# Gated delta-rule attention with a mixture of experts on 8 cores: routers inside the steps, four shared PSUM banks, GELU kept in PSUM, a new order of the stages

## The chip, the cores and the metric

One Trainium2 chip, all 8 cores, each with one of the eight examples (256 tokens of 256 features). The time is the device time of the slowest core in microseconds. Weights come from HBM in every launch. Nothing is exchanged between cores: the one thing that needs all examples (which experts are in use at all) is worked out by each core from all of x.

## The reference, cut to what matters

```python
xn = layernorm(x)
q, k, v = silu(causal_conv4(xn @ W_qkv.T))     # 16 key heads, 32 value heads of 128
q, k = l2norm(q), l2norm(k)                    # each key head serves two value heads
beta, decay = sigmoid(xn @ W_b.T), exp(-exp(A_log) * softplus(xn @ W_a.T + dt_bias))
for t:                                         # per value head, state 128 x 128
    state = state * decay[t]
    state = state + outer(k[t], (v[t] - k[t] @ state) * beta[t])
    o[t] = q[t] @ state
s = rms(o * silu(xn @ W_z.T)) * norm_w @ W_out.T
probs = softmax(gelu(xn @ rw1) @ rw2);  wgt, idx = top_k(probs, 2)
for e in 8 experts, k in 2 choices:
    Ye = gelu(xn @ w1[e] + b1[e]) @ w2[e] + b2[e];  Ce = gelu(b1[e]) @ w2[e] + b2[e]
    out += any(idx[:, :, k] == e) * wgt[k] * where(idx[k] == e, Ye, Ce)
return x + s * silu(out)
```

## The kernel before, in words

The kernel has two stages, `prologue` and `main_phase`, each a block of five instruction queues (SP, POOL = `gpsimd`, ACT = `scalar`, DVE = `vector`, PE = `tensor`); the second begins on all engines when the first has ended on all. Every value that must keep float32 accuracy goes through TensorE as two float16 parts, an upper ("hi") and a lower one ("lo"), in three products. Weights are loaded twice: once as float32 (`weights_raw`, 1 MB for a head or half an expert, by SP, ring of three), once cast to float16 by a DMA of POOL (`front_w_hi`, `out_w_hi`, `expert_hi`). POOL then makes the lower part of each 512 columns, raw minus hi (`low_half`, line 65), four such for a head and four for half an expert.

**Prologue.** It loads x, normalizes and transposes it (`xT_hi`, `xT_lo`), makes the decay and beta rows and columns (DVE and ACT in turn, lines 368 to 388), and runs the routers: of the core's own example, and, since the reference asks whether an expert is used by any token, of the seven others (`x_other`, lines 302, 316, 440, 447, 461), two tiles of 128 tokens at a time. The choice of two experts (`probabilities`, `softmax`, `choose`, `counts`) is a chain of small DVE instructions, each waiting for the one before. POOL splits head 0 and the first half expert meanwhile. DVE's queue has the first other x ahead of the decays.

**Steps.** `main_phase` runs over 16 items j; item j is key head j with its two value heads, and half an expert (`NE` = 8 experts, two halves each). Each engine has a hand-written list of stages, `at_lag(lag, stage, ...)`; in round s a stage works on item s - lag. The list is all there is of scheduling: an engine does its list strictly in order, and each stage waits on semaphores for its inputs (`ready`) and for its buffers to be free (`spare`, `take`). PE: `project_qk`, `project_v`, `project_z`, transposes to tokens and back, `similarities`, the inverse of a triangular matrix by doubling in two chains (`level_P`, `level_X`, levels 0 to 6), `solve`, `residual`, `correct`, `state`, `on_state`, `outputs` for two chunks of 128 tokens, `y_T`, `out`; and `hidden`, `product`, `bias_only` of the half expert. ACT has the copies out of PSUM, SiLU and GELU; DVE the convolution taps (line 1126), masks and differences; POOL the splits, `rnorm` and `y_rms` (power -0.5), `E_strict`, `identity_beta`, `A_lo`, `y_unit`.

The eight PSUM banks are b_P, b_X, b_s, expert_ps (`b_e`, in which the two halves of an expert are summed) and three `shared` ones; `bank_of` says which use lies in which, and `used_before` lists for each use whose readers it waits for. `hidden` writes a shared bank, ACT puts its GELU into the SBUF tile `hidden_gelu` (line 1043), casts it to `hidden_hi`, and DVE makes `hidden_lo` (line 1276).

POOL's list, with `head_hi` the DMA of item x.j + 2 (so head s in round s) and `head_lo` the splits of item x.j + 1 (also head s in round s):

```python
at_lag(5, rms)
at_lag(2, head_hi)
at_lag(3, A_lo)
at_lag(1, expert_hi)
at_lag(2, decays_strict)
at_lag(1, entering)
at_lag(1, head_lo, 0)
at_lag(5, y_unit)
```

It is followed by `head_lo` 1, `gated_1`, `weigh_k`, `head_lo` 2 and 3, `expert_lo` 0, and in the next round `expert_lo` 1, `unit` (rnorm), `expert_lo` 2 and 3.

Of the kernel before, what the change touches and what calls it, by code (L numbers as in the profile page):

```python
# [9 lines left out]
F16 = mybir.dt.float16  # L10
# [4 lines left out]
P = 128  # L15
H = 256
# [12 lines left out]
LAG = 5  # L29
# [5 lines left out]
FRING = 4  # L35
# [3 lines left out]
ROUTE_EXP = 3  # L39
OTHER_EXP = ROUTE_EXP + 20  # L40
COUNTED = OTHER_EXP + 18
# [26 lines left out]
def prologue(nc, A, S, NB, NHK):  # L68
# [3 lines left out]
    NPAIR = A["x"].shape[0] // N  # L72
    NTO = (NPAIR - 1) * NT
    NV = 2 * NHK
    W2 = 64
    OEARLY = 6

    with ExitStack() as c:
# [6 lines left out]
        def bank(name, shape):  # L85
# [3 lines left out]
        stats = sb("ln_stats", [P, NT + NTO, 6])  # L89
        mv = sb("ln_mean_var", [P, NT + NTO, 2])  # L90
        vare = sb("ln_var_eps", [P, NT + NTO])
        rstd = sb("ln_rstd", [P, NT + NTO])
        epst = sb("ln_eps", [P, NT + NTO])
        halft = sb("ln_minus_half", [P, NT + NTO])
        xn = sb("x_normed", [P, NT, H])
        xo = sb("x_other", [P, NTO, H])
        xoh, xol = sb("xT_other_hi", [P, 2, KH, N], F16), sb("xT_other_lo", [P, 2, KH, N], F16)
        h1 = sb("router_hidden", [P, 2, N])
# [4 lines left out]
        consts = sb("small_inputs", [P, SMALL])  # L103
        part = dict(zip(("ident", "wab", "rw1", "rw2", "rank", "dtb", "alog"),
                        np.cumsum([0, P, KH * W2, KH * P, NE, NE, 1]).tolist()))
        cut = lambda n, w: consts[:, part[n]:part[n] + w]
        wab, rw1, rw2, rank = cut("wab", KH * W2), cut("rw1", KH * P), cut("rw2", NE), cut("rank", NE)
# [3 lines left out]
        rw1h = sb("rw1h", [P, KH * P], F16)  # L111
        rw1l = sb("rw1l", [P, KH * P], F16)
# [4 lines left out]
        class Route:  # L117


            def __init__(self, name, tiles):  # L120
                self.tiles = tiles
                wide, one = [P, tiles, NE], [P, tiles]
                self.lg = sb(f"{name}_logits", wide)
                self.t0 = sb(f"{name}_shifted", wide)
                self.pr = sb(f"{name}_probs", wide)
                self.m0 = sb(f"{name}_first", wide)
                self.m1 = sb(f"{name}_second", wide)
                self.red = sb(f"{name}_reduced", one)
                self.w0 = sb(f"{name}_first_prob", one)
                self.w1 = sb(f"{name}_second_prob", one)  # L130
                self.cnt = sb(f"{name}_cnt", [P, 2 * NE])

        own, oth = Route("own", NT), Route("other", NTO)
        actv = sb("active", [P, 2 * NE])
        part1 = sb("active_w1", [P, NT, NE])
        a0, a1 = S["a0"], S["a1"]
        ones = sb("ones", [P, P])
        gb1 = sb("gelu_b1", [P, NE * IC])
        gb1s = S["gb1s"]

        pt = [bank(f"xT_ps{i}", [P, NT, KH, P]) for i in range(2)]
        pp = [bank(f"router_ps{i}", [P, N]) for i in range(2)]
        pab = bank("decay_beta_ps", [W2, N])
        plg = [bank("own_logits_ps", [P, NT, NE]), bank("other_logits_ps", [P, NTO, NE])]
        pgt = bank("columns_ps", [P, NT, W2])
        pct = plg[0][:, :, :].rearrange("p t e -> p (t e)")

        s_x = sem("own_x_loaded")
        s_xo = [sem(f"other_x_loaded{i}") for i in range(2)]
        s_c = sem("small_inputs_loaded")  # L150
        s_c2 = sem("attention_inputs_loaded")
# [11 lines left out]
        s_h1 = sem("router_hidden_in_psum")  # L163
        s_h1c = sem("router_hidden_gelu")
        s_lg = sem("logits_in_psum")
# [4 lines left out]
        s_r = sem("route_step")  # L170
        s_ex = sem("route_exp")
        s_cnt = sem("counts_summed")
        s_gb = sem("gelu_b1_done")
# [1622 lines left out]
```

## Time and profile before

| | |
|---|---|
| median of 3 runs | 506.68 us (505.83 to 507.85) |
| the profiled execution, its own time | 509.74 us |
| its span, slowest core (4) | 507.9 us |
| spans of the others | 494.5 to 505.3 us |
| median of the dies | 501.1 us, clock 0.951; 500.2 us, clock 0.946 |
| busy on core 4 | PE 392.3 (77%), DVE 349.1, ACT 332.3, POOL 329.1 us |
| HBM read | 74.07 MB |

A row of a timeline gives the start, the duration, the engine, the line of the kernel, the operation and its tiles, and in brackets how long the engine had stood idle before it and what ended that. PEclk or "clock" is the granted TensorE clock as a share of 2.4 GHz; 0.50 is the lower of its two levels, 1.2 GHz. Busy time of PE is that of matmuls whose ends are modelled.

### The profile page before, as it was taken

The numbers are of one execution on the slowest core, as the hardware profiler recorded it, in microseconds if no ns is written. First come the engines' busy times: TensorE is split into PE (matmuls) and PEld (weight loads), VectorE is DVE, ScalarE is ACT, GpSimd is POOL, SyncE is SP. The second block draws the span as 40 slices with busy tenths as digits, with TensorE's granted clock in tenths as the row PEclk, the third lists the DMA queues.
The fourth block names the chain that finished last, engine by engine and source line by source line (L and its number), as shares of the span: only waits on it lengthen the run. The fifth ranks groups of instructions, "written<-read, shape, count | busy, mean of one in ns | idle before, by whom it ended". The sixth has DMA issues, their size and how long they took to land.

```text
span 507.9 us, 11886 instructions; the slowest of 8 cores (494.5 to 507.9 us)
## 1 busy us (share of the span) xinstructions
PE 392.3 (77%) x4170; PEld 330.4 (65%) x4170; DVE 349.1 (69%) x910; ACT 332.3 (65%) x851; POOL 329.1 (65%) x329
## 2 busy tenths in 40 slices
PE   3035908296998989898788898988889699998874
PEld 1024706174776778787677786877768588886752
DVE  3167373466698859587758486978778669988444
ACT  1052306175888869697768596978779678986752
POOL 3027104549687787879687787797979589935321
PEclk9999957788999989899989798999999989998997
DMA  8960007593667636463837264637373935000000
GB/s 176 254 162 1 1 0 150 183 185 109 168 181 158 175 108 148 134 163 101 176 106 172 89 148 133 152 111 172 110 177 90 176 101 95 1 3 1 1 1 21
DMA packets 16905, 58.34 MB, mean 115 GB/s; under 512 B 1832, under 2 KB 6480, under 8 KB 12752
## 3 DMA queue, kind: packets, MB, share of 16 engines
q1 hardware_dynamic: 10064, 40.82, 27.3%
q0 software_dynamic: 6784, 16.78, 18.9%
q8 instruction: 34, 0.56, 0.5%
q14 instruction: 23, 0.19, 0.2%
HBM read 74.07 MB, written 0.29 MB: 146 GB/s over the span
## 4 chain that ended last, share of the span: by engine, by line
POOL 37%; DMA 24%; issue 18%; PE 3%; DVE 1%; POOLq 1%; ACT 0%
DMA front_w_hi<-in_wattn 21%; POOL expert_lo L65 14%; POOL front_w_lo L65 5%; POOL y_rms L889 4%; DMA expert_hi<-in_wexp 3%; POOL y_unit L895 3%; POOL out_w_lo L65 3%; POOL rnorm L860 2%; POOL k_weighted L869 2%; POOL y L883 2%; POOL E_strict_beta L854 1%; PE b_shared L1404 1%; POOL A_lo L875 1%; PE b_shared L1608 0%; POOLq L693 0%
## 5 line engine op out<-in xcount | busy, mean ns | idle before, releaser
L65 POOL TENSOR_TENSOR expert_lo<-weights_raw,expert_hi 128x512 f16<-128x512 f32 x64 | 86.5, 1372 | 10.9 <-DMA expert_hi<-in_wexp 10.9
L1126 DVE SCALAR_TENSOR_TENSOR conv<-b_shared,conv_w,conv 128x255 f32<-128x255 f32 (+2 forms) x192 | 83.0, 474 | 8.4 <-ACT conv L928 7.5
L65 POOL TENSOR_TENSOR front_w_lo<-weights_raw,front_w_hi 128x512 f16<-128x512 f32 x48 | 55.4, 1159 | 48.0 <-DMA front_w_hi<-in_wattn 48.0
L979 ACT CAST X_XT<-b_X 128x256 f16<-128x256 f32 x160 | 60.0, 375 | 8.7 <-PE b_X L1520 8.5
L1205 DVE TENSOR_TENSOR neg_P<-b_P,level_masks 128x128 f16<-128x128 f32 x160 | 45.8, 286 | 23.8 <-PE b_P L1508 23.2
L1508 PE MATMUL b_P<-X_XT,A_hi 128*128 128x64 f16 x384 | 43.5, 195 | 3.6 <-ACT X_XT L979 1.9
L1520 PE MATMUL b_X<-neg_P,X_XT 128*128 128x64 f16 x320 | 40.6, 194 | 5.6 <-DVE neg_P L1205 5.6
L1520 PE MATMUL b_X<-X_XT,neg_P 128*128 128x64 f16 x320 | 40.3, 193 | 0.0
L1034 ACT ACTIVATE yT<-b_shared,norm_w 128x512 f16<-128x512 f32 x16 | 11.0, 688 | 41.6 <-PE b_shared L1597 41.5
L860 POOL TENSOR_TENSOR rnorm<-ssq,minus_half 128x4 f32<-128x4 f32 x16 | 22.7, 1421 | 22.8 <-DVE ssq L1139 22.7
L928 ACT ACTIVATE conv<-b_shared,conv_w 128x256 f32<-128x256 f32 x64 | 26.8, 471 | 15.2 <-PE b_shared L1380 15.0
L1597 PE MATMUL b_shared<-identity,y_unit 128*128 128x128 f32 x64 | 11.8, 315 | 30.6 <-POOL y_unit L895 30.3
L1210 DVE TENSOR_TENSOR residual<-v_tok,b_s 128x256 f16<-128x256 f32 x16 | 6.7, 421 | 41.4 <-PE b_s L1554 41.3
L1418 PE MATMUL expert_ps<-expert_hi,hidden_hi 128*128 128x256 f16 x128 | 34.9, 272 | 0.3
L1418 PE MATMUL expert_ps<-expert_lo,hidden_hi 128*128 128x256 f16 x128 | 34.9, 272 | 0.0
L1418 PE MATMUL expert_ps<-expert_hi,hidden_lo 128*128 128x256 f16 x128 | 34.9, 272 | 0.0
L1520 PEld LDWEIGHTS b_X<-neg_P,X_XT 128*128 128x128 f16 x320 | 28.3, 98 | 8.8 <-DVE neg_P L1205 7.7
L1276 DVE TENSOR_TENSOR hidden_lo<-hidden_gelu,hidden_hi 128x512 f16<-128x512 f32 x32 | 33.9, 1060 | 0.0
L1508 PEld LDWEIGHTS b_P<-X_XT,A_hi 128*128 128x128 f16 x384 | 28.3, 100 | 8.2 <-DVE neg_P L1205 3.8
L1043 ACT ACTIVATE hidden_gelu<-b_shared,b 128x256 f32<-128x256 f32 x64 | 26.9, 471 | 8.0 <-PE b_shared L1404 7.8
L1597 PEld LDWEIGHTS b_shared<-identity,y_unit 128*128 128x128 f32 x64 | 8.0, 160 | 33.6 <-issue 33.6
L1404 PE MATMUL b_shared<-xT_hi,expert_hi 128*128 128x256 f16 x128 | 26.8, 293 | 4.0 <-POOL expert_lo L65 3.0
(274 smaller groups left out, 1468.7 us busy)
## 6 DMA issues: line engine op xcount, KB each, us to landing
weights_raw<-in_wattn SPq DMA_DIRECT2D x16, 1024.0 KB, 6.2
weights_raw<-in_wexp SPq DMA_DIRECT2D x16, 1024.0 KB, 4.8
expert_hi<-in_wexp POOLq DMA_DIRECT2D x16, 512.0 KB, 9.9
front_w_hi<-in_wattn POOLq DMA_DIRECT2D x16, 384.0 KB, 8.4
decay_rows<-decay_scratch SPq DMA_DIRECT2D x16, 256.0 KB, 7.8
out_w_hi<-in_wattn POOLq DMA_DIRECT2D x8, 256.0 KB, 10.6
x_other<-in_x SPq DMA_DIRECT2D x1, 1024.0 KB, 17.9
x_other<-in_x SPq DMA_DIRECT2D x1, 768.0 KB, 20.8
```

The lines of the kernel that those rows point to most:

```text
L65: return g.tensor_tensor(S[lo][:, slot, here], S["raw"][:, raw % RAWS, cols], S[hi][:, slot, here], ALU.subtract)
L860: g.tensor_tensor(rn[:], ssq[:], S["half"][:], ALU.pow).then_inc(s_rn, 1)
L928: ins = a.activation(cv[:, m, :], (raw_qk, raw_v)[half][:, m % 2 * T:(m % 2 + 1) * T], ACT.Copy, scale=tap_weight(S, x.j, m, 3))
L979: a.copy(grown(XX[x.q], ch, k), grown(b_X, ch, k)).then_inc(s_X[ch], 1)
L1043: ins = a.activation(g32[:, g, k, :], hid[g][:, k, :], ACT.Gelu, bias=S["b1"][:, n:n + 1])
L1126: ins = v.scalar_tensor_tensor(cv[:, m, old:], src, tap_weight(S, x.j, m, tap), cv[:, m, old:], ALU.mult, ALU.add)
L1205: v.tensor_tensor(new, src, mk.unsqueeze(1).to_broadcast(wide), ALU.mult).then_inc(s_nP[ch], 1)
L1276: v.tensor_tensor(gl[:, g], g32[:, g], gh[:, g], ALU.subtract).then_inc(s_gl[g], 1)
L1404: last = mm(hid[g][:, k, :], w[:, x.j % ERING, first:first + P], xn[:, kk, :], start=(m == 0 and kk == 0), stop=(m == 2 and kk == KH - 1))
L1418: last = mm(b_e[:, t, :], a[:, g, k, t * P:(t + 1) * P], w[:, x.j % ERING, rows:rows + H], start=first, stop=(x.j % 2 == 1 and g == 1 and ...
L1508: last = mm(compact(b_P[:, 2 * ch + w, :], k), Ah[x.q][:, unit(ch, w), :], blocks(XX[x.q][:, ch, 0, w, :], k, 0), start=True, stop=True)
L1520: grow = lambda a, lhs, rhs: mm(blocks(b_X[:, ch, a, w, :], k, a), lhs, rhs, start=False, stop=True, skip_group_check=True)
```

## The change

- The prologue keeps only the core's own x, the decays and the first splits. `x_other` and its buffers, the router and its choices, and the GELU of b1 go. SP's order of loads changes.
- The steps get new stages: SP loads one other example a round (`other_x`, rounds 0 to 6), DVE `other_stats`, POOL `other_rstd`, DVE `other_norm`, PE `other_T`, ACT `other_hi`, DVE `other_lo`, PE `other_router`, ACT `other_gelu`, PE and DVE `other_logits`; the own router in rounds 0 and 1; the choices in pieces (`own_probs`, `own_choice`, `own_gates`, `other_probs`, `other_choice`, `other_counts`, `actives`).
- `expert_ps` goes; four banks are shared, and `experts` is a use of bank 0, added to `ffn_sum` in every round.
- The GELU is written back to its PSUM bank; `hidden_hi` and `hidden_lo` are made from there, and the bank is free after `hidden_lo`.
- The lists of all engines are in a new order, with other lags (`LAG` is 8); `front_w` has three slots in place of four.

```diff
-LAG = 5
+LAG = 8
-FRING = 4
+FRING = 3
@@ prologue, sync
-            sp.dma_start(xo[:, 0:OEARLY], x[:, NT:NT + OEARLY, :]).then_inc(s_xo[0], 16)
-            for n, to in (("b1", S["b1"]), ("nmask32", nmask32), ("cw", S["cw"]), ("nw", S["nw"]), ("b2", S["b2r"])):
-                sp.dma_start(to[:], A[n]).then_inc(s_c2, 16)
+            sp.dma_start(nmask32[:], A["nmask32"]).then_inc(s_nm, 16)
             sp.dma_start(S["raw"][:, 1], A["wexp"][0]).then_inc(S["s_raw"][1], 16)
-            sp.dma_start(xo[:, OEARLY:], x[:, NT + OEARLY:NT + NTO, :]).then_inc(s_xo[1], 16)
+            for n, to in (("cw", S["cw"]), ("b1", S["b1"])):
+                sp.dma_start(to[:], A[n]).then_inc(S["s_c2"], 16)
             sp.dma_start(S["raw"][:, 2], A["wattn"][1]).then_inc(S["s_raw"][2], 16)
@@ main_phase, banks
-        b_e = bank("expert_ps", [P, NT, H])
-        shared = [bank(f"b_shared{i}", [P, 512]) for i in range(3)]
+        shared = [bank(f"b_shared{i}", [P, 512]) for i in range(4)]
-            "qk": 2, "v": 0, "z": 0, "qk_tok": 1, "v_tok": 2, "qk_T": 1, "sims": 1,
-            "out0": 2, "out1": 2, "y_T": 1, "prod": 0, "hidden0": 1, "hidden1": 0, "bias": 0,
+            "qk": 2, "v": 3, "z": 3, "qk_tok": 1, "v_tok": 3, "qk_T": 1, "sims": 2,
+            "out0": 1, "out1": 0, "y_T": 2, "prod": 1, "hidden0": 0, "hidden1": 3, "bias": 0,
+            "other_T": 2, "other_h": 1, "other_l": 0, "own_h": 3, "own_l": 3, "counts": 0, "experts": 0,
+            "tail_gates": 0, "tail_bias": 3, "tail_out": 0,
@@ sync and gpsimd
+            def other_x(x):
+                if x.j < NO:
+                    spare(sp, s_oT, x.j, PAIR)
+                    sp.dma_start(xo[x.q][:], A["x"].rearrange("(n p) h -> p n h", p=P)[:, NT * (x.j + 1):NT * (x.j + 2), :]) \
+                        .then_inc(s_xo[x.q], 16)
+            def other_rstd(x):
+                if x.j < NO:
+                    ready(pool, s_omv, x.j)
+                    spare(pool, s_oxn, x.j)
+                    g.tensor_tensor(ovar[:], omv[:, :, 1], S["eps"][:], ALU.add).then_inc(s_ov, 1)
+                    ready(pool, s_ov, x.j)
+                    g.tensor_tensor(ors[:], ovar[:], S["half"][:, 0:NT], ALU.pow).then_inc(s_ors, 1)
             def step(at_lag):
+                at_lag(2, head_lo, 2)
+                at_lag(3, decays_strict)
+                at_lag(4, A_lo)
+                at_lag(2, head_lo, 3)
+                at_lag(5, gated_1)
+                at_lag(2, entering)
+                at_lag(2, other_rstd)
+                at_lag(2, head_hi)
+                at_lag(3, weigh_k)
+                at_lag(2, expert_lo, 0)
                 at_lag(2, expert_lo, 1)
                 at_lag(2, unit)
+                at_lag(5, rms)
                 at_lag(2, expert_lo, 2)
                 at_lag(2, expert_lo, 3)
...
                 at_lag(1, head_lo, 0)
                 at_lag(5, y_unit)
                 at_lag(1, head_lo, 1)
...
+                at_lag(0, expert_hi)
@@ scalar, vector
-                    ins = a.activation(g32[:, g, k, :], hid[g][:, k, :], ACT.Gelu, bias=S["b1"][:, n:n + 1])
+                    ins = a.activation(hid[g][:, k, :], hid[g][:, k, :], ACT.Gelu, bias=S["b1"][:, n:n + 1])
-                a.copy(gh[:, g], g32[:, g]).then_inc(s_gh[g], 1)
+                a.copy(gh[:, g], hid[g]).then_inc(s_gh[g], 1)
-                v.tensor_tensor(gl[:, g], g32[:, g], gh[:, g], ALU.subtract).then_inc(s_gl[g], 1)
+                v.tensor_tensor(gl[:, g], hid[g], gh[:, g], ALU.subtract).then_inc(s_gl[g], 1)
-                if x.j % 2:
...
+                dve.wait_ge(s_rt, GATES)
@@ tensor: product, and the order (lag, stage) around it
+                if g == 0:
+                    take(x, "experts")
                 ready(pe, s_gl[g], x.j)
+                at_lag(2, hidden, 0)
+                at_lag(4, state)
...
+                at_lag(2, other_T)
...
+                at_lag(2, product, 0)
...
+                at_lag(2, product, 1)
...
+                at_lag(5, y_T)
...
+                at_lag(2, other_router)
...
+                at_lag(1, hidden, 1)
...
+                at_lag(2, other_logits)
...
+                at_lag(4, outputs, 1)
...
+                at_lag(5, out)
...
+                at_lag(1, bias_only)
...
+                at_lag(0, project_qk)
...
+                at_lag(1, project_z)
```

## Rows read from the trace of the kernel before

**Rows 1.** TensorE's timeline: start us, us, engine, line, operation, [idle before <- releaser].
```profile
74.02 0.61 PE L485 MATMUL own_logits_ps<-own_cnt,ones 128*128 128x16 f32 x2 [10.88 <-DVE other_cnt L347]
...
76.72 0.59 PE L1380 MATMUL b_shared<-xT_hi,front_w_hi 128*128 128x256 f16 x2 [1.66 <-PEq L78]
```

**Rows 2.** POOL's timeline of the start.
```profile
47.77 4.58 POOL L65 TENSOR_TENSOR expert_lo<-weights_raw,expert_hi 128x512 f16<-128x512 f32 x4
...
77.11 0.60 POOL L803 DMA_DIRECT2D expert_hi<-in_wexp  x1 [24.76 <-POOLq L78]
```

**Rows 3.** DVE's timeline of the start.
```profile
23.04 2.06 DVE L292 BATCH_NORM_STATS2 ln_stats<-x_other 128x6 f32<-128x256 f32 x6 [13.14 <-DMA x_other<-in_x]
...
36.82 0.20 DVE L388 TENSOR_SCALAR neg_gin_cols<-gin_beta_cols 128x64 f32<-128x64 f32 x1
...
76.00 0.17 DVE L427 TENSOR_TENSOR bias_only_gate<-active_gate,gate 128x16 f32<-128x16 f32 x1
```

**Rows 4.** Stretches: length, busy PE, PEld, DVE, ACT, POOL, clock, DMA, GB/s; then POOL's front issues (ns).
```profile
0.00:25.00 25.00, 3.97 (x16) 2.34 (x16) 6.15 (x18) 2.24 (x3) 4.71 (x15) 1.00 0.93 214
...
76.70:100.70 24.00, 13.27 (x96) 9.89 (x96) 9.83 (x19) 10.00 (x18) 12.62 (x13) 0.78 0.69 176
...
270.40:297.40 27.00, 23.70 (x255) 20.46 (x253) 18.43 (x49) 19.45 (x52) 19.89 (x21) 0.87 0.48 125
...
322.60:345.90 23.30, 20.92 (x254) 18.21 (x252) 18.66 (x49) 19.39 (x52) 19.85 (x20) 1.00 0.55 144
...
L812 POOL DMA_DIRECT2D front_w_hi<-in_wattn x14: 625/639/639, 100.7 to 421.6; - x14
```

**Rows 5.** Longest waits of 100.7 to 421.6: us, times, longest.
```profile
POOL front_w_lo L65 <- DMA front_w_hi<-in_wattn: 48.0, 13, 6.8
...
PE b_shared L1597 <- POOL y_unit L895: 28.8, 10, 4.8
```

**Rows 6.** One round's timelines, POOL and TensorE.
```profile
268.97 1.47 POOL L889 TENSOR_TENSOR y_rms<-y_mean_sq_eps,minus_half 128x4 f32<-128x4 f32 x1
...
270.40 0.64 POOL L812 DMA_DIRECT2D front_w_hi<-in_wattn  x1
...
278.98 1.15 POOL L65 TENSOR_TENSOR front_w_lo<-weights_raw,front_w_hi 128x512 f16<-128x512 f32 x1 [3.59 <-DMA front_w_hi<-in_wattn]
...
281.27 1.09 PE L1597 MATMUL b_shared<-identity,y_unit 128*128 128x128 f32 x4 [3.05 <-POOL y_unit L895]
```

**Rows 7.** A stretch after the wait, TensorE alone.
```profile
281.00:287.00 6.00, 5.73 (x35) 0.50 0.06 10
```

**Rows 8.** Loads: issue of the start (SP's timeline), KB and us to landing (DMA views).
```profile
10.49 2.43 SPq L186 DMA_DIRECT2D weights_raw<-in_wexp  x1
...
weights_raw<-in_wexp SPq DMA_DIRECT2D x1, 1024.0 KB, 16.7
...
x_other<-in_x SPq DMA_DIRECT2D x1, 768.0 KB, 20.8
...
front_w_hi<-in_wattn POOLq DMA_DIRECT2D x16, 384.0 KB, 8.4
```

**Rows 9.** One other pair's router on TensorE in the start.
```profile
42.40:45.60 3.20, 3.05 (x14) 1.00 0.00 0
```

**Rows 10.** Prices: the page's groups, and single lines (ns min/median/max).
```profile
L1276 DVE TENSOR_TENSOR hidden_lo<-hidden_gelu,hidden_hi 128x512 f16<-128x512 f32 x32 | 33.9, 1060 | 0.0
...
L316 DVE TENSOR_TENSOR xT_other_lo<-xT_ps,xT_other_hi x7: 660/692/693, 35.2 to 59.5; 128x512 f16<-128x512 f32 x7
...
L302 DVE TENSOR_SCALAR x_other<-x_other,ln_mean_var,ln_rstd x14: 395/410/1446, 27.6 to 57.3; 128x256 f32<-128x256 f32 x14
...
L238 ACT CAST xT_other_hi<-xT_ps x7: 579/586/587, 34.6 to 58.9; 128x512 f16<-128x512 f32 x7
...
L201 POOL TENSOR_TENSOR ln_rstd<-ln_var_eps,ln_minus_half x3: 747/1356/1663, 5.0 to 41.6; 128x2 f32<-128x2 f32 x1, 128x6 f32<-128x6 f32 x1, 128x8 f32<-128x8 f32 x1
...
L1291 DVE SCALAR_TENSOR_TENSOR ffn_sum<-expert_ps,gate,ffn_sum x16: 474/475/478, 151.6 to 483.0; 128x256 f32<-128x256 f32 x16
```

More of the change, by code:

```diff
@@ L474, in _ @@
             last.then_inc(s_gt, 1)
-            logits(0)
-            for p in range(1, NPAIR):
-                if p + 1 < NPAIR:
-                    transposes(p + 1)
-                router(p)
-                if p > 1:
-                    logits(p - 1)
-            logits(NPAIR - 1)
-            pe.wait_ge(s_r, COUNTED)
-            pe.wait_ge(s_cst, 7)
-            mm(pct, ones[:], own.cnt[:], start=True, stop=False)
-            mm(pct, ones[:], oth.cnt[:], start=False, stop=True).then_inc(s_cnt, 1)
 def main_phase(nc, A, S, NB, NHK):
@@ L719, in take @@
             for back, before in used_before[use]:
[L720 removed]
+                first, end = items.get(before, (0, NJ))
+                if first <= x.j - back < end:
                     for s in readers[before]:
[L722 removed]
+                        ready(nc.tensor, s, x.j - back - first)
                     return
@@ L1433, in bias_only, with other_T, router @@
                 last.then_inc(s_b1, 1)
+            def other_T(x):
+                if x.j < NO:
+                    take(x, "other_T")
+                    ready(pe, s_oxn, x.j)
+                    for t in range(NT):
+                        for k in range(KH):
+                            last = nc.tensor.transpose(otherT[:, t, k, :], xo[x.q][:, t, k * P:(k + 1) * P], ident[:])
+                    last.then_inc(s_oT, 1)
+            def router(to, hi, lo):
+                for n, (w, xn) in enumerate(((rw1h, hi), (rw1l, hi), (rw1h, lo))):
+                    for k in range(KH):
+                        last = mm(to, w[:, k * P:(k + 1) * P], xn[:, k, :], start=(n == 0 and k == 0), stop=(n == 2 and k == KH - 1))
+                return last
@@ new lines, in other_router, with other_logits @@
+            def other_router(x):
+                if x.j < NO:
+                    take(x, "other_h")
+                    ready(pe, s_ol, x.j)
+                    router(other_h, xoh, xol).then_inc(s_orr, 1)
+            def other_logits(x):
+                if x.j < NO:
+                    take(x, "other_l")
+                    ready(pe, s_ohc, x.j)
+                    for t in range(NT):
+                        last = mm(other_l[:, t], h1[:, t * P:(t + 1) * P], rw2, start=True, stop=True)
+                    last.then_inc(s_olg, 1)
@@ new lines, in own_router, with own_logits, count @@
+            def own_router(x):
+                if x.j == 0:
+                    take(x, "own_h")
+                    router(own_h, xh, xl).then_inc(s_wrr, 1)
+            def own_logits(x):
+                if x.j == 0:
+                    take(x, "own_l")
+                    pe.wait_ge(s_whc, 1)
+                    for t in range(NT):
+                        last = mm(own_l[:, t], h1w[:, t * P:(t + 1) * P], rw2, start=True, stop=True)
+                    last.then_inc(s_wlg, 1)
+            def count(x):
+                if x.j == NO - 1:
+                    take(x, "counts")
+                    pe.wait_ge(s_rt, COUNTED)
+                    mm(counted, ones[:], own.cnt[:], start=True, stop=False)
+                    mm(counted, ones[:], oth.cnt[:], start=False, stop=True).then_inc(s_cnt, 1)
```

817 lines of the change are left out of this document (437 added, 380 removed).

## The prediction

> **What bounds the kernel now.** The profiled execution took 509.74 us, 1.8 above its span on core 4 and 3.1 above the median of the runs, 506.68. I make the sum against 509.74 and take 3.1 off at the end. The two dies are level in the table, so one core's trace speaks for all.
>
> I read the timelines of the start first. The steps begin at 76.7 us; TensorE has just stood 10.9 us for the router counts [rows 1]. What a reader should look for is what the steps themselves need of those 76.7 us. POOL has split the first expert's weights by 47.77 + 4.58 = 52.4 and then stands 24.8 us until the stage closes [rows 2]. DVE stood 13.1 us for the other examples' x before it went on with the decays; the last thing of theirs, the negated columns, is written at 37.0; from there to 76.2 it serves the routers, but for one cast of the identity and one of the masks [rows 3]. So the routers hold the start at two places: a load in front of the decays, and their own chain.
>
> Then the rounds. POOL issues each head's front weights once a round, 14 times from 100.7 to 421.6: 13 rounds, 24.7 us each. In a round at clock 1.00, 23.3 us long, TensorE is busy 20.9, POOL 19.9, ACT 19.4, DVE 18.7; in one of 27.0 us TensorE has 23.7 at clock 0.87 [rows 4]. No engine is full, so a wait must close the loop, and the waits of this stretch name it: POOL stands 48.0 us, 3.7 a round, for the front weights, and TensorE 28.8 us for y_unit [rows 5]. POOL's order explains both: issue at 270.40, a few short instructions, 3.59 us of standing until the landing, one split, and only then y_unit; TensorE stands 3.05 us for it, until 281.27 [rows 6]. After that wait it ran six microseconds at the low one of its two levels (0.50, that is 1.2 GHz), worth up to 3.0 us of full speed [rows 7]. Other rounds of the same wait stay at 1.00.
>
> **The start: -48 us.** Gone are seven pairs' loads, norms, transposes and routers, all choices and the GELU of b1. The decays come 13.1 us earlier, so their end at 37.0 becomes 24 [rows 3]. Then the loads rule: POOL may split expert 0 when its raw weights are in, and they landed at 10.5 + 16.7 = 27.2, with 0.79 MB of x_other ahead of them in SP's queue. At the 214 GB/s of the first 25 us that is 3.7 us: 23.5 [rows 4, 8]. SP's own order changes too (b1, conv_w, norm_w and b2 go behind, the masks stay ahead), which is small. Plus 4.6 for the split [rows 2] and 0.6 for the crossing (76.2 to 76.7) [rows 1, 3]: 28.7 in place of 76.7. Bounds: -50 if the load gains two more, -43 if it lands as now and head 0's split is late.
>
> **The first rounds: -4 us.** Head 2's front issue stood at 100.7, 24.0 after the steps began [rows 1, 4]. Now POOL has to have split head 1, done `entering`, and stood for the stats of the first other pair, whose load is fourth in SP's queue. The queues carry ahead of it two raw loads of 1 MB, two casts of 0.5, and some 0.5 of rows and x: 3.6 MB, 20 us at 176 GB/s [rows 4]. Bounds -10 and +4.
>
> **The rounds: -20 us.** *Removed.* Behind the front issue now lie weigh_k, four expert splits (4.6 alone), rnorm and y_rms (1.47; rnorm is the same kind on the same shape) before the first split that needs it: over 7.6 us, against a landing of 8.4 in the median [rows 2, 6, 8]; before there were A_lo, E_strict, identity_beta and an issue. Of 3.7 us a round 0.8 or less stay. The ring of front weights falls to three, so an issue waits for project_z of three heads back, two PE rounds earlier: nothing, and if POOL ran a round ahead it would only pay its lead back. `expert_hi` goes out a round earlier than its use; it waits there for the products of t - 3, with the next round's head split behind it; TensorE runs these at a third of its round, so nothing, at worst the lead.
>
> *Added, in seven rounds.* TensorE: four transposes, six matmuls, two small ones, 14 instructions in 3.05 us in the start [rows 9], 218 ns each, where a round's 254 take 82 ns each [rows 4]. The bounds are 14 x 82 = 1.1 and 3.05; I take 1.5, near the pace of the rounds, with something over for the float32 transposes. DVE: stats 0.7 (2.06 for six), norms 0.82 (410 each, 1446 beside POOL), xT_lo 0.69, two aggregates and a copy some 0.4 (by the 0.17 of another small one): 2.6 [rows 3, 10]. ACT: a cast of 0.59 and a GELU of half as many columns, at most 1.1 [rows 10]. POOL: a sum and a power, the latter 0.75 for two columns to 1.66 for eight, together 1.0, behind DVE's aggregates and with the front issue queued after it [rows 10]. SP: one load, at the end of its round; the decay rows of the next round are queued behind its wait, with a round to spare. The choices are 17 small DVE steps in rounds 0 and 1 and about 25 in rounds 8 to 14, 0.2 to 0.35 each, some 9 us in all; DVE stands over 4 us a round now [rows 3, 4], so nothing, at most 9. ACT's table loads stay two a round, GELUs and SiLUs still being two groups; a few more come around the two exponentials.
>
> *Changed.* hidden_lo takes one input from PSUM. In SBUF it takes 1060 ns in the mean; its twin xT_other_lo, from PSUM, at most 693 also beside POOL's splits [rows 10]: -0.37 twice a round. GELU and cast keep their prices. expert_add comes in every round, two of 0.475: +0.95 in each second one [rows 10].
>
> Sums of a router round: TensorE 20.9 + 1.5 = 22.4; POOL 19.9 + 1.0 = 20.9; DVE 18.7 + 2.6 + 0.5 - 0.7 = 21.1; ACT 20.5. Later TensorE has 20.9. Four fixed queues as full as this are not without waits: I take 23.2, about the shortest round at clock 1.00 now, and gain 13 x (24.7 - 23.2) = 20. Ends: 21.5 (-42), and 24.7 with 1.3 more in the router rounds (+9).
>
> The Trainium skill ("SBUF — State Buffer", the section on the shared port) has the port pair of DVE and GpSimd as a lock that makes the later one stand. By it two fp32 norms would hold POOL for 0.8 us in seven rounds, 6 us more if POOL is the bound. The spread from 395 to 1446 ns of the norms agrees that one of the two stands.
>
> **The end: 0.** From the last front issue to the end lie 86.3 us. `out` stays at lag 5 with `add` last; state, on_state and solve 1 go a lag later without moving it. 8 us either way.
>
> **Sum.** 509.7 - 48 - 4 - 20 = 437.7 for that execution, 435 for the median.
>
> **Rivals.**
> *Another wait takes the landing's place.* Rounds stay at 24.7, with the router 26.0: 435 + 7 x 2.8 + 6 x 1.5 = 464. For it: the cover barely matches the landing, and the hidden banks are now held until the lower halves are made. Against: rounds of 23.3 exist with that very wait in them.
> *The clock gives less once the gaps close.* From 20.9 busy at 1.00 and 23.7 at 0.87, 0.81 would give 25.0, with the router and waits 26: 435 + 13 x 2.8 = 471. Whole rounds at 1.00 and 90% busy speak against [rows 4]. The Trainium skill ("TensorE: Matmul & The Clock Gate", Part 1, the peak-current limiter) puts a die at 13/16 of the clock when several of its cores run dense matmuls; these rows show whole rounds without it.
> *The loads hold the start longer.* Splits and casts share the queues worse than counted, and the steps begin at 40: 446.
> *Slower.* Bank 0 goes within one round from hidden0 to the products, the other pair's logits, out1 and bias_only, each handed on over ACT or DVE. If product 0, at the head of TensorE's queue, stands for hidden_lo behind DVE's full queue as it stands for y_unit now, 3.05 us, and runs at the low level after it, 3.0 more [rows 6, 7], on top of the router's and the old wait, a round takes 23.2 + 6.1: 435 + 13 x 6.1 = 514. It decides from 5.5 us a round. Against: with three banks shared the waits of TensorE on readers of banks do not even appear among the longest [rows 5].
> That the new order as such does nothing is the first rival.
>
> **Chances.** A measurement of this kernel can tell about 0.5%, 2.5 us, from no change. Forecast 0.62 (own range 418 to 452), other wait 0.22, clock 0.06, late start 0.05, slower 0.04, nothing 0.01. 418 to 472 leaves out less than 2 in 10: rounds even shorter, the slow rival, the worst clock. Faster 0.95, same 0.01, slower 0.04.
>
> **What would show it.** Right: the first project_qk near 29 us, straight after a split by POOL; front issues 23 us apart; front_w_lo standing under 1 us a round; no wait of 3 us for y_unit; hidden_lo near 0.69. Wrong: rounds of 25 or more, the front issue late behind the other pair's stats, or TensorE standing on a bank's reader.

## The result, and the profile after

The changed kernel takes 456.11 us in the median of 4 runs (454.9 to 457.57), the one before beside it 507.26: a ratio of 0.900, 95% interval 0.896 to 0.903. The ratios here leave disturbed executions out, the medians don't. The profiled execution has a span of 452.9 on core 0. My point was 435 and the range 418 to 472: the time lies inside, 21 us above the point. In spans, 507.9 should have become 436 and became 452.9, so 17 us of the sum are wrong.

TensorE's timeline at the start, where [rows 1] had the steps begin at 76.7:

```profile
28.92 0.58 PE L1549 MATMUL b_shared<-xT_hi,rw1h 128*128 128x256 f16 x2 [6.82 <-PEq L77]
29.30 0.63 PE L1549 MATMUL b_shared<-xT_hi,rw1l 128*128 128x256 f16 x2
29.72 0.63 PE L1549 MATMUL b_shared<-xT_lo,rw1h 128*128 128x256 f16 x2
30.15 0.63 PE L1480 MATMUL b_shared<-xT_hi,front_w_hi 128*128 128x256 f16 x2
```

The front issues by the view of their line (ns, first and last start) and their landing, and the shortened tile by its own view:

```profile
L703 POOL DMA_DIRECT2D front_w_hi<-in_wattn x14: 591/609/625, 49.6 to 350.5; - x14
...
DMA to landing us min/median/max: 4.6/6.4/8.2
...
L1223 DVE TENSOR_TENSOR hidden_lo<-b_shared,hidden_hi x32: 674/679/692, 53.2 to 401.2; 128x512 f16<-128x512 f32 x32
```

Steps begin at 28.9, 13 rounds take 300.9 us, 23.15 each, and `hidden_lo` stands at 0.68. From the last issue to the end lie 102.4 us, where before there were 86.3. The waits between 72 and 350:

```profile
ACT X_XT L880 <- PE b_X L1682: 20.2, 31, 2.0
POOL y L774 <- DVE o_chunk L1184: 20.0, 11, 4.7
POOL expert_hi L694 <- issue: 17.4, 12, 5.5
PEld b_X L1682 <- DVE neg_P L1150: 16.8, 22, 2.7
```

Against [rows 5]: POOL's wait for the front weights and TensorE's for y_unit are both gone. POOL now waits for DVE, and TensorE for DVE's masks. Four stretches between project_qk starts and the last to the end (columns as in [rows 4]):

```profile
190.40:214.40 24.00, 22.35 (x268) 19.39 (x269) 21.22 (x55) 20.07 (x54) 20.69 (x23) 1.00 0.74 158
214.40:235.80 21.40, 20.78 (x255) 18.18 (x255) 19.99 (x55) 18.95 (x52) 18.04 (x20) 1.00 0.62 137
235.80:261.60 25.80, 22.64 (x255) 19.07 (x255) 23.52 (x57) 21.98 (x55) 21.26 (x23) 0.93 0.85 164
373.30:452.90 79.60, 65.08 (x656) 52.72 (x655) 48.04 (x127) 51.33 (x154) 27.41 (x29) 0.86 0.02 5
```

The first three are a round with a router, one without, and the one with `other_choice`. The even 23.15 is a mean over three kinds of round. The same last stretch of the kernel before, from its last project_qk:

```profile
437.27:507.90 70.63, 56.30 (x605) 46.19 (x601) 46.93 (x117) 45.08 (x133) 28.66 (x27) 0.94 0.02 5
```

After its last project_qk the new order leaves TensorE 656 matmuls in place of 605, and the stretch takes 79.6 us in place of 70.6. TensorE is busy 8.8 us longer in it, but not all of that is more work, since its clock is 0.86 there in place of 0.94. Core 7 of the same execution has 0.94:

```profile
372.54:449.30 76.76, 60.41 (x656) 49.34 (x655) 48.08 (x127) 51.46 (x154) 27.41 (x29) 0.94 0.02 5
```

At the same clock the end is thus 6.1 us longer than before, with 4.1 us more for TensorE. Between the cores with 0.94 and 0.86 it differs by 2.8 us.

### The profile page after: what moved, and what is told of

The parts are those of the page before. It is cut to its first block, busy times and chain, and to the rows that moved or that the text cites. A ratio compares the mean times of both kernels' runs of the same rounds, so it can differ in the third digit from the quotient of the medians.

```text
span 452.9 us, 11961 instructions; the slowest of 8 cores (448.5 to 452.9 us)
## 1 busy us (share of the span) xinstructions
PE 377.8 (83%) x4170; PEld 319.0 (70%) x4170; DVE 369.9 (82%) x932; ACT 332.0 (73%) x855; POOL 309.4 (68%) x340
## 4 chain that ended last, share of the span: by engine, by line
PE 38%; DVE 26%; issue 10%; ACT 7%; POOL 7%; DMA 4%; SPq 0%; ACTq 0%; DVEq 0%; POOLq 0%
DVE conv L1071 6%; PE b_shared L1518 5%; PE b_shared L1770 4%; DVE E_incl_beta L1105 4%; PE b_shared L1504 4%; DMA x_other<-in_x 4%; PE b_X L1682 4%; PE b_shared L1480 3%; DVE neg_P L1150 2%; PE b_shared L1734 2%; PE b_P L1670 2%; PE b_s L1750 2%; POOL front_w_lo L67 2%; DVE x_other L1249 1%; ACT L844 1%
## 5 line engine op out<-in xcount | busy, mean ns | idle before, releaser
L67 POOL TENSOR_TENSOR expert_lo<-weights_raw,expert_hi 128x512 f16<-128x512 f32 x64 | 76.6, 1218 | 0.0
L1670 PE MATMUL b_P<-X_XT,A_hi 128*128 128x64 f16 x384 | 43.9, 196 | 8.9 <-DVE neg_P L1150 7.0
L774 POOL TENSOR_TENSOR y<-o_chunk,silu_z 128x256 f32<-128x256 f32 x16 | 11.7, 728 | 51.0 <-DVE o_chunk L1184 51.0
L1682 PEld LDWEIGHTS b_X<-neg_P,X_XT 128*128 128x128 f16 x320 | 27.1, 98 | 22.0 <-DVE neg_P L1150 20.2
L1670 PEld LDWEIGHTS b_P<-X_XT,A_hi 128*128 128x128 f16 x384 | 28.6, 103 | 15.7 <-DVE neg_P L1150 11.7
L1518 PE MATMUL b_shared<-expert_hi,hidden_hi 128*128 128x256 f16 x128 | 34.9, 273 | 0.0
L1518 PE MATMUL b_shared<-expert_hi,hidden_lo 128*128 128x256 f16 x128 | 34.9, 273 | 0.0
L1518 PE MATMUL b_shared<-expert_lo,hidden_hi 128*128 128x256 f16 x128 | 34.9, 272 | 0.0
L944 ACT ACTIVATE b_shared<-b_shared,b 128x256 f32<-128x256 f32 x64 | 25.9, 444 | 10.0 <-PE b_shared L1504 9.8
L751 POOL TENSOR_TENSOR rnorm<-ssq,minus_half 128x4 f32<-128x4 f32 x16 | 16.7, 1046 | 23.1 <-DVE ssq L1084 22.7
L1105 DVE TENSOR_TENSOR_SCAN E_incl_beta<-decay_rows,identity_beta 128x512 f32<-128x512 f32 x16 | 29.3, 1830 | 2.4 <-POOL k_weighted L760 2.3
L1770 PE MATMUL b_shared<-out_w_hi,yT 128*128 128x256 f16 x128 | 28.3, 307 | 1.9 <-DVE yT L1197 1.9
L1480 PE MATMUL b_shared<-xT_hi,front_w_hi 128*128 128x256 f16 x128 | 26.1, 288 | 2.2 <-DVE own_logits L1311 2.2
L1480 PE MATMUL b_shared<-xT_lo,front_w_hi 128*128 128x256 f16 x128 | 26.2, 289 | 0.0
```

The source lines that it names most:

```text
L67: return g.tensor_tensor(S[lo][:, slot, here], S["raw"][:, raw % RAWS, cols], S[hi][:, slot, here], ALU.subtract)
L1105: v.tensor_tensor_scan(E1b[:].rearrange("p u t -> p (u t)"), dbc[x.q][:].rearrange("p v t -> p (v t)"), Ib[:].rearrange("p u t -> p (u t)" ...
L1480: last = mm(to[:, m % 2 * T:(m % 2 + 1) * T], w[:, slot, k * 768 + m * P:k * 768 + (m + 1) * P], xn[:, k, :], start=(n == 0 and k == 0), s ...
L1518: last = mm(experts[:, t, :], a[:, g, k, t * P:(t + 1) * P], w[:, x.j % ERING, rows:rows + H], start=first, stop=(g == 1 and k == 1 and m ...
L1670: last = mm(compact(b_P[:, 2 * ch + w, :], k), Ah[x.q][:, unit(ch, w), :], blocks(XX[x.q][:, ch, 0, w, :], k, 0), start=True, stop=True)
L1682: grow = lambda a, lhs, rhs: mm(blocks(b_X[:, ch, a, w, :], k, a), lhs, rhs, start=False, stop=True, skip_group_check=True)
```

## The experiments

Each kernel was timed against the kernel before. "Rounds" are the mean distance of POOL's front issues in the profile, from the second to the eighth (the router rounds) and from there to the fourteenth. Between two kernels with different medians beside them, a difference of medians and one of ratios can part by a few microseconds; where it matters both are given.

| kernel | ratio (95%) | median us | rounds, early / late |
|---|---|---|---|
| before | 1 | 507 to 510 | 24.4 / 25.2 |
| after | 0.900 (0.896 to 0.903) | 456.1 | 23.8 / 22.8 |
| e1_before_issue_first | 0.917 (0.907 to 0.926) | 467.7 | 21.1 / 21.5 |
| e2_after_issue_late | 1.072 (1.063 to 1.081) | 547.6 | 29.5 / 30.5 |
| e3_after_no_other_pairs | 0.836 (0.830 to 0.841) | 426.0 | 21.1 / 21.4 |
| e4_after_gelu_sbuf | 0.912 (0.905 to 0.919) | 466.0 | 24.2 / 23.6 |
| e5_choices_spread | 0.907 (0.900 to 0.914) | 459.6 | 23.8 / 23.4 |
| e6_norm_on_act | 0.917 (0.912 to 0.922) | 465.0 | 25.6 / 22.4 |
| e7, both | 0.925 (0.920 to 0.930) | 469.1 | 25.5 / 23.7 |
| e8_no_other_choices | 0.881 (0.874 to 0.887) | 446.2 | 23.9 / 21.0 |
| e9_choices_behind_scan | 0.891 (0.886 to 0.896) | 452.7 | 24.0 / 22.2 |
| e10_first_masks_on_pool | 0.914 (0.908 to 0.919) | 465.4 | 24.5 / 23.3 |
| e11_last_expert_late | 0.899 (0.896 to 0.902) | 457.1 | 24.1 / 22.7 |
| e12_pool_gap_for_scan | 0.885 (0.880 to 0.890) | 451.4 | 23.3 / 22.6 |

### The landing: the issue moved alone, in either kernel

```diff
 e1, POOL's list of the kernel before
+                at_lag(2, head_hi)
                 at_lag(2, expert_lo, 1)
...
-                at_lag(2, head_hi)
                 at_lag(3, A_lo)
```

> The kernel before, with the issue of the next front weights moved from behind the expert splits and y_rms to the first place of POOL's round; nothing else. Theory (POOL's wait for the landing, 3.7 us a round, closes the loop of the rounds before): the wait for front_w_hi falls under 1 us a round, the waits of TensorE for y_unit shrink, rounds go from 24.0 to 23.0 or less, 485 to 493 us. Rival (another wait takes its place, the rounds were held by the order as a whole): the landing wait goes and the time stays at 500 to 507.

Measured 467.7: 43 us less by one line moved, about twice what I expected. Between front issues, rounds fall from 24.7 to 21.0 in the mean, by 3.7, POOL's whole wait per round in [rows 5]. But the edit moves that very instruction within the round. Project_qk, which it leaves in place, gives 3.4: from the third to the last, the kernel before and e1 (columns as in [rows 4]) take

```profile
117.76:437.27 319.51, 281.51 (x3225) 241.94 (x3226) 243.17 (x626) 248.44 (x648) 258.52 (x251) 0.96 0.55 137
```

```profile
117.92:393.57 275.65, 266.69 (x3228) 233.47 (x3227) 251.82 (x628) 248.27 (x650) 258.14 (x248) 1.00 0.64 154
```

Of the 43.9 us between them, TensorE's own busy time is 14.8, for the same matmuls: its clock is 1.00 in place of 0.96. So removing the wait gave back the slow stretches behind it as well ([rows 7]), and up to a third of the gain is of that kind; no run parts the two. TensorE's wait for `y_unit` is 1.5 us in all, where it was 28.8. From 143 to 269 POOL is now busy 118.5 of 126 us and TensorE 122.3: with the landing covered, both are nearly full.

```diff
 e2, POOL's list of the changed kernel
-                at_lag(2, head_hi)
...
                 at_lag(2, expert_lo, 3)
+                at_lag(2, head_hi)
                 at_lag(1, head_lo, 0)
```

> The changed kernel, with the issue of the next front weights put back behind the expert splits, straight ahead of the first split that needs it. Theory (the early issue is what keeps the landing off the path): POOL works 18.2 us a round and would then stand for the whole landing of 6.4, so rounds of 24.6 in place of 22.9, 13 x 1.7 = 22 us more: 475 to 480. Rival (POOL has the slack, since TensorE and DVE bound the rounds now): POOL stands some 5 us a round for front_w_hi, and the time stays within 4 us of 456.

Measured 547.6, slower than the kernel before, and 91 us above the changed one where I expected 22. Its longest waits between 59.2 and 446.5, and TensorE in one round:

```profile
POOL front_w_lo L67 <- DMA front_w_hi<-in_wattn: 101.1, 13, 10.5
DVE residual L1155 <- PE b_s L1716: 67.0, 10, 7.3
PEld b_shared L1759 <- issue: 61.6, 10, 6.8
PE b_shared L1759 <- POOL y_unit L786: 60.7, 10, 6.7
```

```profile
212.31 1.09 PE L1759 MATMUL b_shared<-identity,y_unit 128*128 128x128 f32 x4 [5.54 <-POOL y_unit L786]
```

and POOL behind it:

```profile
221.28 0.73 POOL L774 TENSOR_TENSOR y<-o_chunk,silu_z 128x256 f32<-128x256 f32 x1 [2.83 <-DVE o_chunk L1184]
```

My sum took POOL's work and one landing. But the wait goes round: POOL stands 7.8 us for the landing, `y_unit` behind it is late, TensorE stands 6.1 for that, its `outputs` reach DVE late, and POOL then stands again for `o_chunk` (2.83 us in the round shown, 25.7 in all). The landing itself takes 8.5 us in the median here, where it took 6.4 in the changed kernel. How the 91 us divide among these I have not shown: POOL stands 20.0 us for `o_chunk` in the changed kernel too. The clock falls again too. From the third to the last project_qk, the changed kernel and e2 take

```profile
70.72:373.32 302.60, 280.69 (x3303) 242.71 (x3303) 276.94 (x707) 251.93 (x654) 242.97 (x259) 0.98 0.69 147
```

```profile
79.93:464.83 384.90, 303.98 (x3303) 259.64 (x3302) 271.02 (x707) 253.65 (x653) 241.76 (x259) 0.88 0.44 115
```

Of the 82.3 us more, 23.3 are TensorE's busy time for the same 3303 matmuls.

### What the routers and the choices cost in the rounds

e3 drops all stages of the other pairs (`other_x` to `other_counts`), e8 only `other_exp`, `other_choice`, `other_counts` and the shift; both count the own pair twice in place of the others:

```diff
-                at_lag(4, other_choice)
-                at_lag(7, other_counts)
...
-                mm(counted, ones[:], oth.cnt[:], start=False, stop=True)
+                mm(counted, ones[:], own.cnt[:], start=False, stop=True)
```

> The changed kernel without the other pairs: their loads, norms, transposes, routers and choices are left out, and the counts are taken of the core's own pair alone. It prices what the change moved into the rounds. Theory (DVE is the bound of the seven router rounds, and the small choice steps add to two rounds): router rounds fall from 22.7 to 24.2 to the 21.3 of the later ones, 7 x 2.0 = 14, and the two choice rounds by 4.5 each, so 433 (430 to 437). Rival (TensorE's own 1.5 us a round is the price and the choices are hidden): 7 x 1.5 = 10, so 446.

> The changed kernel without the other pairs' choices: their loads, norms and routers stay, their softmax, choices and counts are left out, and the counts are taken of the core's own pair. Against the run without the other pairs (426.0) it prices the routers alone. Theory: the choices cost the 4.5 us each of two rounds, so 447, and the routers 21 us, 3 a round. Rival (the choices' cost reaches further, as their round breaks the level chain): 440, and the routers 2 a round.

Measured 426.0 and 446.2. The choices cost what the theory said: by the ratios 0.900 - 0.881, 9.7 us. The routers cost far more than the 14 us of e3's theory, and what e8's had, 21: 20.2 by the medians, 19.5 by the spans, 23 by the ratios, so some 3 a round. Six router rounds of e8, and six of the same place in e3 (columns as above):

```profile
72.27:215.87 143.60, 130.93 (x1526) 112.30 (x1525) 129.02 (x331) 115.35 (x293) 112.64 (x123) 0.98 0.65 159
```

```profile
65.45:191.91 126.46, 120.69 (x1447) 104.09 (x1445) 112.46 (x288) 109.26 (x282) 107.84 (x114) 0.99 0.78 162
```

The six rounds are 17.1 us longer. DVE has 16.6 us more work in them, TensorE 10.2, ACT 6.1, POOL 4.8. DVE had 14 us to spare in e3's stretch, and the stretch grew by more than DVE's added time all the same. Which engine's addition sets the 17.1 these two runs don't say, as all got more work at once.

### More and less work for DVE

```diff
 e4
-                    ins = a.activation(hid[g][:, k, :], hid[g][:, k, :], ACT.Gelu, bias=...)
+                    ins = a.activation(g32[:, g, k, :], hid[g][:, k, :], ACT.Gelu, bias=...)
```

The cast and `hidden_lo` read g32 as well, and the GELU waits for g32 to be free.

> The changed kernel with GELU writing to a tile in SBUF again, from which the cast and hidden_lo read. Theory (DVE bounds the router rounds): hidden_lo goes from 0.69 to about 1.06, +0.74 us of DVE a round; in the nine rounds where DVE is fullest it counts whole, +7, in the others not: 463 (460 to 466). Rival (TensorE bounds all rounds): within 2 us of 456. Second rival (all rounds pay, and the wait of the product for hidden_lo too): 16 x 0.74 = 12, so 468.

Measured 466.0, 10 us more by the medians and 6 by the ratios, at the upper end of the first theory. `hidden_lo` takes 0.86 in the median and up to 3.36. DVE's busy time grows by 9.0 us (369.9 to 378.9) and the span by 10.2, so here time added to DVE alone does count whole. Late rounds pay too (23.6 against 22.8), which the first theory had excluded. So the GELU in PSUM is worth 6 to 10 of the 51 us.

```diff
 e6
+    a.activation(xo[x.q][:, t, :], xo[x.q][:, t, :], ACT.Identity, bias=osh[:, t:t + 1], scale=ors[:, t:t + 1])
```

> The changed kernel with the two norms of the other pair made by ScalarE (scale and shift from two columns), for which DVE makes the shift column, one small step. Theory (DVE bounds the seven router rounds, at 22.4 busy of 22.7 to 24.2): DVE loses 0.8 to 1.8 us a round and gains 0.2, the rounds fall by 1.0 each until TensorE's 22.4 bounds them: 449 to 452. Rival (ScalarE, at 19 to 20 busy, and its place in the queue ahead of silu_z delay as much as DVE gains): 455 to 458.

Measured 465.0, on the rival's side and 7 us beyond it. The view of that tile, ACT's instruction and what ACT waited for (us, times):

```profile
L967 ACT ACTIVATE x_other<-x_other,other_shift,other_rstd x14: 583/593/602, 57.5 to 206.7; 128x256 f32<-128x256 f32 x14
...
  DVE other_shift L1261: 18.1, 7
```

ACT stands 18.1 us in seven rounds for the small column from DVE, 2.6 each, with everything of its queue behind it. Other places in ACT's list weren't tried.

```diff
 e10
+                at_lag(3, first_mask, 0)     (POOL, behind gated_1)
+                at_lag(3, first_mask, 1)
-                at_lag(2, mask, 0, 0)        (DVE)
-                at_lag(2, mask, 0, 1)
```

> The changed kernel with the first level's two masks (neg_P from A, both inputs in SBUF, 486 ns in the mean) made by POOL right behind y in place of DVE. Theory (DVE bounds the router rounds, at 22.4 of 22.7 to 24.2): DVE loses 1.0 us a round, seven router rounds fall by as much, the others a little through fewer waits: 447 (445 to 450). Rival (the level chain bounds, and POOL does them later): TensorE waits for neg_P at level 0 up to 1 us a round, 460 or more. Second rival (TensorE bounds, nothing moves): 455 to 458.

Measured 465.4, the first rival. But its mechanism shows only in part: TensorE's waits for these masks are 2.3 us in all between 72 and 350. The rest of the 9 us I have not located. In e6 and here DVE's busy time falls by some 6 us (from 369.9 to 364.2 and 363.1) and the kernel gets 9 us slower: work taken off DVE gave nothing back at either new place.

### Where the choices stand

e5 takes the 20 steps of counts and choices one at a time, at four places of DVE's list.

```diff
                 at_lag(4, S_lo)
+                at_lag(5, other_part, 4)
...
                 at_lag(4, right_side_1)
+                at_lag(5, other_part, 5)
```

> The changed kernel with the 20 DVE steps of the counts and of the other pairs' choices taken one at a time, four to a round, in rounds 9 and 11 to 14, in place of bunches of 4, 8 and 8 in rounds 8, 10 and 13; counts and actives two rounds later. Theory (the two bunches cost 4.5 us each because they fill DVE in one round, while TensorE bounds the rounds after the last router at 21.3 with 1.5 us of DVE to spare): the rounds of 25.8 and 26.3 fall to 22.0 or less, 449 us (447 to 452). Rival (a step with two SBUF inputs is stretched beside POOL's splits wherever it stands, and each breaks the chain of levels): 454 to 458.

Measured 459.6: no gain, the rival. The trace shows a cause. DVE, and then POOL at that time:

```profile
272.92 4.75 DVE L1273 TENSOR_TENSOR other_probs<-other_shifted,other_reduced 128x112 f32<-128x112 f32 x1
```

```profile
272.93 1.16 POOL L67 TENSOR_TENSOR front_w_lo<-weights_raw,front_w_hi 128x512 f16<-128x512 f32 x1
274.05 1.26 POOL L745 TENSOR_TENSOR E_strict_beta<-E_incl_beta,identity_beta 128x512 f32<-128x512 f32 x1
275.27 1.14 POOL L766 TENSOR_TENSOR A_lo<-A,A_hi 128x512 f16<-128x512 f32 x1
276.38 1.14 POOL L67 TENSOR_TENSOR out_w_lo<-weights_raw,out_w_hi 128x512 f16<-128x512 f32 x1
```

This step of 112 columns lasts from the start of a row of four POOL instructions to its end, and one other of the nine with two SBUF inputs took 4.66 us beside a row of the same four. Of the rest, four took 0.66 to 1.05, no longer than one POOL instruction, and three 0.27. In the changed kernel the first such step of each bunch of the other pairs is stretched (1.44, 1.90, 2.78), and those behind it aren't:

```profile
L1273 DVE TENSOR_TENSOR other_probs<-other_shifted,other_reduced x1: 1898/1898/1898, 251.9 to 251.9; 128x112 f32<-128x112 f32 x1
...
L1273 DVE TENSOR_TENSOR other_first<-other_probs,other_first_prob x1: 276/276/276, 254.1 to 254.1; 128x112 f32<-128x112 f32 x1
```

Spreading them multiplied the chances to pay: beyond their bare times these nine steps stand 11.2 us in all in e5, and 5.3 in the changed kernel. The first step doesn't always pay for those behind it, though. In the own pair's choice two steps in a row, 0.17 each at their shortest, each stood for one of two adjoining splits of POOL:

```profile
50.94 1.22 DVE L1273 TENSOR_TENSOR active_gate<-own_second,own_second_prob 128x16 f32<-128x16 f32 x1
52.19 1.07 DVE L1273 TENSOR_TENSOR gate<-active_w,active_gate 128x16 f32<-128x16 f32 x1
```

```profile
50.95 2.28 POOL L67 TENSOR_TENSOR expert_lo<-weights_raw,expert_hi 128x512 f16<-128x512 f32 x2
```

What decides whether DVE gets in after one instruction or after four, no run shows. e7 has both edits:

> Both edits together: the choices spread over rounds 9 and 11 to 14, and the norms on ScalarE. They touch different rounds, so by both theories the gains add: 443 (440 to 447). Rival: neither helps, 454 to 458.

Measured 469.1: the losses add. From this reading came two kernels. e9 puts each bunch behind the scan, which has two SBUF inputs itself, three of the four a round later than before:

```diff
                 at_lag(2, decays)
+                at_lag(3, other_probs)
+                at_lag(5, other_choice)
+                at_lag(7, other_counts)
+                at_lag(9, actives)
```

> The changed kernel with the other pairs' counts, choices and actives in their bunches, but each right behind the scan that makes E_incl_beta, in rounds 9, 11, 13 and 15. Theory, formed on the run that spread them (459.6, no gain; there a step of 112 columns took 4.75 us, just as long as four instructions of POOL in a row): a step with two inputs in SBUF that comes while POOL works back to back stands until POOL's row of work ends; the first of a bunch pays, those behind it take 0.27 each. The scan has two SBUF inputs and pays that wait already, so a bunch behind it costs its bare 8 x 0.27 = 2.2 us, part of it in DVE's slack: the 10.8 us of the choices fall to 3 or 4, 449 us (447 to 452). Rival (DVE's added time counts, wherever it stands): no change, 455 to 458.

Measured 452.7, 0.891 against 0.900: faster, by half of what I expected, and the two intervals (to 0.8959, from 0.8960) only just part. Every choice step of the other pairs is at its bare price:

```profile
L1273 DVE TENSOR_TENSOR other_probs<-other_shifted,other_reduced x1: 274/274/274, 264.4 to 264.4; 128x112 f32<-128x112 f32 x1
...
L1105 DVE TENSOR_TENSOR_SCAN E_incl_beta<-decay_rows,identity_beta x16: 1207/2020/3124, 54.6 to 393.7; 128x512 f32<-128x512 f32 x16
```

The last six rounds take 133.3 us, against 137.0 in the changed kernel and 126.2 in e8 without choices. So the choices fell from 10.8 us to 7.1, not to 3 or 4; the bare time of the steps is 5.3 of that.

e12 adds a wait to POOL, which has time to spare, so that DVE need not stand:

```diff
 expert_lo, part 0, of e9
+                        ready(pool, s_E1b, x.j)
+                        if x.j in GAPS:
+                            pool.wait_ge(s_rt, GAPS[x.j])
```

> The kernel with the choices behind the scan (452.7), in which POOL now waits for the end of that scan, and of the choice steps behind it, before it begins the expert splits. Theory (a DVE step with two SBUF inputs that meets POOL at work stands for it: the scan takes 1.21 us at its shortest and 2.0 in the mean, and POOL has 4 us a round to spare while DVE's time counts whole): the scan takes 1.21 in every round, the splits that met it 1.15 in place of 1.6, and 0.8 us a round come off the rounds that DVE bounds: 445 (442 to 448). Rival (POOL's splits, the landing and y_unit behind them come 1.5 us later each round and TensorE stands for them): 452 to 460.

The scan now takes its shortest time in each of 16 rounds, as said:

```profile
L1109 DVE TENSOR_TENSOR_SCAN E_incl_beta<-decay_rows,identity_beta x16: 1209/1215/1226, 52.6 to 390.4; 128x512 f32<-128x512 f32 x16
```

The ratio is 0.885 against 0.891 in e9 (448.8 us in the profiled execution), a gain of 3 us that the two intervals don't separate, where I expected 8. DVE's busy time fell by 14.5 us (364.3 to 349.8), so most of it didn't come back as time. POOL now stands, between 72 and 350, 16.7 us for the scans and 16.0 for the four bunches, in one round 4.8:

```profile
POOL expert_lo L68 <- DVE E_incl_beta L1109: 16.7, 9, 3.3
POOL expert_lo L68 <- issue: 16.0, 4, 4.8
```

Router rounds gained 0.8, the later ones lost 0.4. Against the changed kernel e12 is clearly faster, 1.7% by the ratios, and it is the fastest here that computes everything.

### The end

```diff
 e11, on PE, and the same for gelu, gelu_hi, gelu_lo, product and expert_add
-                at_lag(2, hidden, 0)
+                at_lag(2, early(hidden), 0)
+                at_lag(3, last(hidden), 0)
```

> The changed kernel with hidden 0, its GELU, cast and lower half, both products and expert_add of the last expert slice alone put one round later, everything else in place. From the last project_qk to the last similarities TensorE is busy 33.2 of 35.2 us, after them 31.9 of 44.4. Theory (the end is long because the deeper order leaves TensorE more work, 65.1 against 56.3 us busy, ahead of the last head's own chain): 4 us of that work move to where TensorE stands anyway, the last similarities come 4 us earlier, 452 to 453. Rival (the last expert's products then stand in front of the last head's solves and tail_out comes later): 456 to 460.

Measured 457.1, no difference. The last similarities came 32.5 us after the last project_qk (375.41 to 407.87) in place of 35.2, 2.7 earlier, and from them to the end it took 46.3 in place of 44.4. So the work could be moved, and most of what that gave was lost behind it.

## Why the prediction was right in the main, and which step failed

**Start, -48: right.** The steps begin at 28.9 (28.7 predicted); the first project_qk is at 30.15, 46.6 earlier than before.

**First rounds, -4: the number right, by the way of counting.** The first front issue comes 20.7 us after the steps begin, 3.3 less than before. But e1 has the same 3.4 (97.3 in place of 100.7) from its place in POOL's list alone. From the first project_qk to the third the changed kernel takes 40.6 us, the one before 41.0, so 0.4 us of the four came; only without the other pairs (e3) is it shorter, 35.3.

**Rounds, -20: the number right, its make-up wrong.** Thirteen rounds of 23.15 against 23.2. But there is no round at 23.2: the router rounds take 23.9 (e8), those without 21.0 to 21.4, and the choices, costed at "nothing, at most 9", cost 9.7. The prices of the router on each engine were right: from e3 to e8 TensorE gets 1.7 us a round, DVE 2.8, ACT 1.0, POOL 0.8, against 1.5, 2.6, 1.1 and 1.0. Wrong was the step from them to the round, which grew by 2.9 and not by TensorE's share. On the other side, I took the shortest round at clock 1.00, 23.3, for what a round needs, though the landing's wait was still in it; e1 has rounds of 21.2 in the old order. The landing gave 3.4 a round, and routers and choices took 29 us of spans, 2.2 a round over 13. The two errors came near to the right mean, which is luck. Counted by project_qk, the rounds are 23.3 where they were 24.6, and 17 us came, not 20.

**Changed parts: right.** `hidden_lo` fell by 0.38 of 0.37 predicted. I priced it as time of one engine; e4 shows 6 to 10 us in the total.

**The end, 0 ± 8: this is the step that failed, +16.1 us.** It explains the 17 in the spans. It has two parts. 7.1 us are bookkeeping: I counted rounds by an instruction that the change itself moves. The last issue now leads the last project_qk by 22.8 us, where it led by 15.7; what the first rounds and the rounds gained there, the stretch behind gave back. 9.0 us are real, and by the cores of the same execution they divide again. Some 6 stand at an equal clock: with `hidden`, `product`, the transposes and the solve at larger lags, TensorE has 51 matmuls and 4.1 us more after the last project_qk, outside the rounds that overlap. The other 3 come with the clock of core 0, 0.86 in place of 0.94. e1 and e3 agree, without routers in the rounds of either: 70.7 us from the last project_qk in the old order, 80.9 in the new, this at a clock of 0.84. I had read that `out` stays at lag 5 and taken the end for unchanged.

**The rivals.** No other wait took the landing's place at 24.7. In the rounds the clock was not the price: router rounds at 1.00 take 24.0. At the end it was a part of it. No wait for a reader of bank 0 is among the longest. The start was on time.

**Where the 55 us of span come from**, by the experiments' spans: the landing -43.6 (before to e1, 507.9 to 464.3); then -40.2 from e1 to e3 (424.1), of which the first project_qk is -46.5 (77.4 to 30.9) and the rest, the new order with its GELU in PSUM, +6.3, with +10.1 of it at the end and -5.3 before the third project_qk; the routers in the rounds +19.5 (e3 to e8, 443.6); the choices +9.3. So by this subtraction of single profiles the new order as such brought nothing but the early issue and the early start. A build of the old order with the early issue and the routers in its rounds was not made; by this table it is where I would go on.

The Trainium skill ("SBUF — State Buffer", section "SBUF: two separate sides") calls the port pair that DVE and GpSimd share an exclusive lock, which a DVE instruction with two SBUF inputs contends for, and which whoever starts first holds for that instruction. The kind of instruction agrees: steps with two SBUF inputs stretch, `hidden_lo` from PSUM stays within 0.674 to 0.692. The length agrees in part: the steps of 0.66 to 1.22 us stood for one instruction of POOL at most, but 4.75 and 4.66 us are four instructions, and there the measurement decides.

## What to carry to other kernels

A DMA issued by an engine that also waits for its landing, ahead of work that others need, can cost its wait in each round of the loop, and TensorE's clock behind that wait too (e1, e2); moving the issue as far ahead in that queue as its buffers allow is one line, to be tried before any new order. In a kernel with four engines near 90% busy, an idle share is no cover for new work: cost each added step at its full time unless a named wait at that very place holds it (e3, e4, e8), and don't count on the full time of a step that is taken away (e6, e10, e12). Count rounds by an instruction that the change does not move, and with every added lag count the work that it shifts behind the last round.

## What the runs showed of the hardware

DVE instructions with two SBUF inputs stood for POOL's work, sometimes for one instruction and sometimes for a whole row: 112 columns took 0.27 us alone, and 0.66 to 1.05, 1.44, 1.90, 2.78, 4.66 and 4.75 beside POOL, and the scan between 1.21 and 3.13. With POOL held back it was 1.21 to 1.23 in all 16 rounds. The reductions of the same tiles stayed at 0.24 to 0.36.

Core 0's granted clock over the last 22.9 us of the changed kernel (430.0 to 452.9) is low, 0.51, which is near the lower level of 1.2 GHz, after waits for single steps of the last head; on core 4 it is 0.77 from 430 to 448. From the last project_qk to the end, the cores of that one execution with a mean clock of 0.86 (0 and 5) took 79.6 and 79.7 us, those with 0.91 to 0.92 (1 to 4 and 6) 77.4 to 78.5, the one with 0.94 (7) 76.8. So the clock is worth some 3 us of the end, though no run held it up there.
